# A mixture-of-experts layer: the last chunk of 512 tokens runs through all eight experts instead of being sorted

**Profiler page.** How to read it: one execution, slowest core, us unless ns; L and a number is a source line. 1 busy time by engine, 2 the same in 40 slices (tenths; PEclk the granted TensorE clock), 3 DMA queues, 4 the chain that set the end, 5 groups by cost and what they waited for, 6 DMA issues and landing times.

```text
span 752.8 us, 12176 instructions
## 1 busy us (share of the span) xinstructions
PE 564.1 (75%) x3221; PEld 498.8 (66%) x3221; DVE 456.5 (61%) x1817; ACT 238.9 (32%) x599; POOL 438.7 (58%) x449
## 2 busy tenths in 40 slices
PE   2794458583898898699997999789996879888200
PEld 2684357582687787588886887679885868777100
DVE  4675797567366777656766675746654754555322
ACT  3512141202235343344443441334432323323000
POOL 6412366635477764346775575537777762777674
PEclk9986557665699987879997897989998999999755
DMA  7298100020867543388785664298896779986322
GB/s 145 45 303 245 33 24 24 23 74 26 283 199 207 159 134 110 99 289 226 195 276 163 199 212 134 91 327 270 260 301 188 226 217 358 303 240 211 102 81 63
DMA packets 85129, 132.91 MB, mean 177 GB/s; under 512 B 14818, under 2 KB 58330, under 8 KB 85062
## 3 DMA queue, kind: packets, MB, share of 16 engines
q1 hardware_dynamic: 73062, 109.39, 47.3%
q0 software_dynamic: 11520, 22.35, 10.5%
q10 hardware_dynamic: 480, 0.41, 0.4%
HBM read 92.01 MB, written 43.75 MB: 180 GB/s over the span
## 4 chain that ended last, share of the span: by engine, by line
PE 39%; POOL 19%; DVE 14%; issue 13%; DMA 8%; SPq 3%; ACT 3%; DVEq 0%; POOLq 0%; ACTq 0%
PE gu L621 13%; POOL gat L1072 12%; PE dn L621 10%; PE mx L621 6%; POOL xbuf L1058 4%; DMA gat<-ybuf,ypos 3%; PE tr L621 3%; PE xTp L793 2%; DMA space<-in_x_dram 2%; PE gu L679 2%; DMA space<-xbuf 1%; PE tr L746 1%; DVE space L1493 1%; DVE space L1502 1%; DMA ybuf<-space 1%
## 5 line engine op out<-in xcount | busy, mean ns | idle before, releaser
L621 PE MATMUL gu<-space 128*128 128x256 f32 x912 | 247.3, 411 | 6.0 <-DVE space L1493 6.0
L1058 POOL DMA_INDIRECT xbuf<-x,pos x180 | 184.0, 1022 | 112.3 <-DVE pos L1379 59.1
L1072 POOL DMA_INDIRECT gat<-ybuf,ypos x180 | 176.3, 979 | 71.2 <-issue 55.2
L1493 DVE SCALAR_TENSOR_TENSOR space<-gu,space 128x256 f32<-128x256 f32 x228 | 108.3, 480 | 160.6 <-ACT space L949 102.6
L949 ACT ACTIVATE space<-gu,space 128x256 f32<-128x256 f32 x228 | 108.0, 474 | 296.7 <-PE gu L621 290.1
L621 PEld LDWEIGHTS gu<-space 128*128 128x128 f32 x912 | 176.1, 207 | 28.1 <-DVE space L1493 7.2
L621 PEld LDWEIGHTS dn<-space 128*128 128x128 f32 x912 | 127.2, 205 | 36.8 <-DVE space L1493 30.9
L621 PE MATMUL dn<-space 128*128 128x128 f32 x912 | 131.5, 291 | 23.0 <-DVE space L1493 23.0
L1045 POOL TENSOR_TENSOR rs<-ve,nhalf 128x8 f32<-128x8 f32 (+2 forms) x23 | 34.1, 1481 | 46.3 <-DVE ve L1294 46.0
L793 PE MATMUL xTp<-cst,space 128*128 128x128 f32 x228 | 49.3, 301 | 15.3 <-DMA space<-xbuf 15.3
L1502 DVE TENSOR_TENSOR space<-dn,space 128x256 f32<-128x256 f32 x114 | 47.3, 415 | 6.3 <-PE dn L621 3.9
(11 more groups left out here) (190 smaller groups left out, 674.8 us busy)
## 6 DMA issues: line engine op xcount, KB each, us to landing
space<-wall SPq DMA_DIRECT2D x114, 450.0 KB, 4.6
space<-xbuf SPq DMA_DIRECT2D x114, 128.0 KB
ybuf<-space SPq DMA_DIRECT2D x114, 128.0 KB
xt<-in_txt_dram SPq DMA_DIRECT2D x16, 256.0 KB, 4.0
xbuf<-zero_rows SPq DMA_DIRECT2D x4, 1024.0 KB, 11.3
xbuf<-zero_rows SPq DMA_DIRECT2D x32, 128.0 KB
out_dram<-gat SPq DMA_DIRECT2D x16, 256.0 KB
xbuf<-x,pos POOLq DMA_INDIRECT x180
```

The lines of the kernel that those rows point to most:

```text
L621: return nc.tensor.matmul(o, l, r, start=a, stop=z_)
L1058: nc.gpsimd.indirect_dma_start(out=xbuf, out_offset=bass.IndirectOffsetOnAxis(pos[0:p, c:c + 1], 0), in_=x2[n % NX2][0:p, m // 2 * D:(m // ...
L1072: nc.gpsimd.indirect_dma_start(out=gat[b][0:p, (k * W4 + j) * D:(k * W4 + j + 1) * D], out_offset=None, in_=ybuf[g], in_offset=bass.Indire ...
L1493: V.scalar_tensor_tensor(hid[q % 4], gu_ps[q % 3][:, SLOT:2 * SLOT], wts[k % NW][:, W_B + HT + t:W_B + HT + t + 1], sil[q % 3], ALU.add, A ...
```

**Timings so far.**

- median of 3 runs: 749.78 us (749.63 to 756.29)
- the profiled execution: 754.74 us, its span 752.8 us
- mean granted TensorE clock: 0.837
- TensorE matmuls busy: 564.1 us (75%)
- VectorE busy: 456.5 us (61%)
- ScalarE busy: 238.9 us (32%)
- GpSimd busy: 438.7 us (58%)

**Reference program.**

```python
logits = xf @ Wg                                   # 8 experts
topw, topi = jax.lax.top_k(logits, 2)
topw = jax.nn.softmax(topw, axis=-1)
comb = zeros((N, 8)).at[arange(N)[:, None], topi].add(topw)
gu = jnp.einsum('nd,edh->enh', xf, Wgu) + bgu[:, None, :]
g, u = jnp.split(gu, 2, axis=-1)                   # 256 hidden each
h = jax.nn.silu(g) * u
eo = jnp.einsum('enh,ehd->end', h, Wd) + bd[:, None, :]
out = jnp.einsum('end,ne->nd', eo, comb)           # d = 128
h = h_before + out
```

**Modification.** The last of the four groups holds three chunks instead of four. The last chunk is neither ranked nor scattered nor gathered: its normalised and transposed tokens, which the gate matmul reads anyway, go through each of the eight experts in two halves of 256 tokens, 16 tiles more, with the weights of the expert loaded for each tile. VectorE adds the bias of each result, multiplies it by the token's share of that expert (zero for six of the eight) and adds it to the residual in place, from which the chunk is stored at the end. The last sorted group has 19 tiles instead of 23. The gathers get other slots: those of a group run up to where the next group's begin, and those of the last group stand beside the dense tiles. Two pairs of semaphores are merged into one each.

```diff
--- before.py
+++ after.py
@@ -64,7 +64,9 @@
 SLOT = 256
 SUB = SLOT // P
 SHIFT = 8
-GROUPS = [(0, 4), (4, 12), (12, 19), (19, 23)]
+GROUPS = [(0, 4), (4, 12), (12, 19), (19, 22)]
+DENSE = CHUNKS - 1
+DENSE_TILES = E * W4 // SUB
 
 
 def width(n):
...
@@ -166,6 +168,8 @@
 def due(step, i, s):
 
     lead, slot = AT[step]
+    if step in ("rank", "place") and i + lead == DENSE:
+        return False
     return s == slot and 0 <= i + lead < CHUNKS and (step not in TEXT_STEPS or is_text(i + lead))
 
 
...
@@ -184,8 +188,11 @@
 TILE_TO = TILE_FROM[1:] + [TILE_FROM[-1] + 2 * KT[-1]]
 
 GATHER_LAG = 6
+DENSE_FROM = TILE_TO[-1]
+DENSE_TO = DENSE_FROM + HT * DENSE_TILES
 GATHER_FROM = [b + GATHER_LAG for b in TILE_TO]
-GATHER_TO = TILE_TO[1:] + [TILE_TO[-1] + GATHER_LAG + 16]
+GATHER_FROM[-1] = DENSE_FROM + GATHER_LAG + 10
+GATHER_TO = GATHER_FROM[1:] + [DENSE_TO + GATHER_LAG]
 SUM_LAG = 3
 OUT_LAG = 2
 AHEAD = 6
...
@@ -210,11 +217,12 @@
 
 UNITS_AT = by_slot([p for g in range(len(GROUPS)) for p in spread(
     [(k, t) for k in range(TILE0[g], TILE0[g + 1]) for t in range(HT)], TILE_FROM[g], TILE_TO[g])])
+DENSE_AT = by_slot(spread([(k, t) for k in range(TILES, TILES + DENSE_TILES) for t in range(HT)], DENSE_FROM, DENSE_TO))
 OPENS_AT = by_slot([(TILE_FROM[g] - 2, g) for g in range(len(GROUPS))])
 GATHER_PAIRS = [p for g, (a, b) in enumerate(GROUPS) for p in spread(
     [(n, j, k) for n in range(a, b) for j in range(width(n)) for k in range(2)], GATHER_FROM[g], GATHER_TO[g])]
 GATHERS_AT = by_slot(GATHER_PAIRS)
-COMBINES_AT = by_slot([(max(at for at, (m, j, k) in GATHER_PAIRS if m == n) + SUM_LAG, n) for n in range(CHUNKS)])
+COMBINES_AT = by_slot([(max(at for at, (m, j, k) in GATHER_PAIRS if m == n) + SUM_LAG, n) for n in range(DENSE)])
 STORES_AT = by_slot([(at + OUT_LAG, n) for at, ns in COMBINES_AT.items() for n in ns])
 assert max(STORES_AT) < ITERS * SLOTS, max(STORES_AT)
 
...
@@ -392,6 +410,7 @@
         idx8 = sb("idx8", [P, W4 * E], U32)
         gap = sb("gap", [P, W4])
         th = sb("th", [P, W4])
+        share = [sb(f"share{i}", [P, W4 * E]) for i in range(2)]
 
         gu_ps = [bank("gu0"), bank("gu1"), bank("gu2")]
         xT_ps = bank("xTp")
...
@@ -572,6 +591,11 @@
                 sp.dma_start(wts[k % NW][:, :], wall[bass.ds(e, 1), :, :].rearrange("o p c -> (o p) c")
                              ).then_inc(wts_in[k % NW], 16)
 
+            def load_expert(k):
+                e, part_of = dense_of(k)
+                wait(sp, W.y_row_ok, k - NW + 1)
+                sp.dma_start(wts[k % NW][:, :], wall[e, :, :]).then_inc(wts_in[k % NW], 16)
+
             def store_tile(k):
                 sp.wait_ge(W.y_row_ok, k + 1)
                 g = tile_group(k)
...
@@ -596,12 +620,17 @@
                         if t == 0:
                             if not any(first_of_group(m) for m in range(k + 1, k + AHEAD + 1)):
                                 load_tile(k + AHEAD)
+                            elif k + AHEAD >= TILES:
+                                load_expert(k + AHEAD)
                         else:
                             if k >= 2 and not any(first_of_group(m) for m in range(k - 1, k + 1)):
                                 store_tile(k - 2)
                             if last_of_group(k):
                                 store_tile(k - 1)
                                 store_tile(k)
+                    for k, t in dense_units(i, s):
+                        if t == 0 and k + AHEAD < TILES + DENSE_TILES:
+                            load_expert(k + AHEAD)
                     if due("text_load", i, s) and chunk_of("text_load", i) not in TEXT_AT[:NXT]:
                         load_text(chunk_of("text_load", i))
                     for g in range(len(GROUPS)):
...
@@ -612,6 +641,9 @@
                     for g in opens(i, s):
                         for k in range(AHEAD):
                             load_tile(TILE0[g] + k)
+            sp.wait_ge(W.dense_ok, DENSE_TILES)
+            sp.dma_start(out[item(DENSE), T_IMG:T, :].rearrange("(p j) d -> p j d", j=W4),
+                         h1_of(DENSE).rearrange("p (j d) -> p j d", j=W4)).then_inc(gat_out[DENSE % NG], 16)
             for m in range(CHUNKS - NG, CHUNKS):
                 sp.wait_ge(gat_out[m % NG], out_before(m))
 
...
@@ -802,6 +834,19 @@
                 for half in range(2):
                     c0 = half * HID + t * P
                     last = mm(gu_ps[q % 3][:, half * SLOT:(half + 1) * SLOT], wts[k % NW][:, c0:c0 + P], xT[k % 2], True, True)
+                last.then_inc(W.gu_ok, 1)
+
+            def dense_gate_up(k, t):
+                q = k * HT + t
+                e, part_of = dense_of(k)
+                if t == 0:
+                    pe.wait_ge(wts_in[k % NW], 16 * (k // NW + 1))
+                    pe.wait_ge(W.x2T_ok, DENSE + 1)
+                wait(pe, W.h_ok, q - 2)
+                for half in range(2):
+                    c0 = half * HID + t * P
+                    last = mm(gu_ps[q % 3][:, half * SLOT:(half + 1) * SLOT], wts[k % NW][:, c0:c0 + P],
+                              x2T[:, part_of * SLOT:(part_of + 1) * SLOT], True, True)
                 last.then_inc(W.gu_ok, 1)
 
             def down(k):
...
@@ -841,6 +886,12 @@
                                 down(k - 1)
                             if last_of_group(k):
                                 down(k)
+                    for k, t in dense_units(i, s):
+                        dense_gate_up(k, t)
+                        if t == 1 and k > TILES:
+                            down(k - 1)
+                        if t == 1 and k == TILES + DENSE_TILES - 1:
+                            down(k)
                     if due("x_T", i, s):
                         x_T(chunk_of("x_T", i))
                     if due("mix", i, s):
...
@@ -968,6 +1018,8 @@
                         silu(k, t)
                         if t == 0 and not last_of_group(k):
                             tile_keep(k + 1)
+                    for k, t in dense_units(i, s):
+                        silu(k, t)
                     if due("gate_tanh", i, s):
                         gate_tanh(chunk_of("gate_tanh", i))
                     if due("x_keep", i, s):
...
@@ -1084,7 +1136,7 @@
                         decayed_image_sums(4)
                     if due("norms", i, s):
                         norms(chunk_of("norms", i))
-                    if s in SCATTER_SLOTS and 0 <= i < CHUNKS:
+                    if s in SCATTER_SLOTS and 0 <= i < DENSE:
                         scatter(i, SCATTER_SLOTS.index(s))
                     for n, j, k in gathers(i, s):
                         gather(n, j, k)
...
@@ -1322,13 +1374,15 @@
             def routing(n):
 
                 p, w = parts(n), width(n)
-                first = n == GROUPS[group_of(n)][0]
+                first = n != DENSE and n == GROUPS[group_of(n)][0]
                 dve.wait_ge(W.idx_ok, n + 1)
                 wait(dve, W.spot_ok, n)
                 top2 = idx8[0:p, 0:w * E].rearrange("p (j e) -> p j e", e=E)[:, :, 0:2]
                 hit4 = hit[0:p, 0:w * 2 * E].rearrange("p (j k e) -> p j k e", k=2, e=E)
                 V.tensor_tensor(hit4, iota[0:p].unsqueeze(1).unsqueeze(1).to_broadcast([p, w, 2, E]),
                                 top2.unsqueeze(3).to_broadcast([p, w, 2, E]), ALU.is_equal).then_inc(W.hit_ok, 1)
+                if n == DENSE:
+                    return
                 dve.wait_ge(W.hit_ok, n + 1)
                 wait(dve, W.rank_ok, n)
                 V.tensor_tensor(mask[0:p, 0:w * E].rearrange("p (j e) -> p j e", e=E), hit4[:, :, 0, :], hit4[:, :, 1, :],
...
@@ -1353,8 +1407,20 @@
                 p, w = parts(n), width(n)
                 dve.wait_ge(W.th_ok, n + 1)
                 w0, w1 = [w2[0:p, (n * 2 + k) * W4:(n * 2 + k) * W4 + w] for k in range(2)]
-                V.tensor_scalar(w0, th[0:p, 0:w], -0.5, 0.5, ALU.mult, ALU.add).then_inc(W.w0_ok, 1)
-                V.tensor_scalar(w1, th[0:p, 0:w], 0.5, 0.5, ALU.mult, ALU.add).then_inc(W.w1_ok, 1)
+                V.tensor_scalar(w0, th[0:p, 0:w], -0.5, 0.5, ALU.mult, ALU.add).then_inc(W.w_ok, 1)
+                V.tensor_scalar(w1, th[0:p, 0:w], 0.5, 0.5, ALU.mult, ALU.add).then_inc(W.w_ok, 1)
+
+            def shares():
+
+                dve.wait_ge(W.w_ok, 2 * DENSE + 2)
+                dve.wait_ge(W.hit_ok, DENSE + 1)
+                hit4 = hit[:, :].rearrange("p (j k e) -> p j k e", k=2, e=E)
+                for k in range(2):
+                    c = (DENSE * 2 + k) * W4
+                    V.tensor_tensor(share[k][:, :].rearrange("p (j e) -> p j e", e=E), hit4[:, :, k, :],
+                                    w2[:, c:c + W4].unsqueeze(2).to_broadcast([P, W4, E]), ALU.mult).then_inc(W.share_ok, 1)
+                dve.wait_ge(W.share_ok, 2)
+                V.tensor_tensor(share[0][:, :], share[0][:, :], share[1][:, :], ALU.add).then_inc(W.share_ok, 1)
 
             def place(n):
 
...
```

(53 more changed lines are left out.)

**After the run.** Change in run time: -4.8%.

| | before | after |
|---|---|---|
| median | 752.65 us (4 runs, 749.63 to 756.29) | 715.01 us (4 runs, 712.75 to 716.95) |
| ratio | | 0.952, 95% interval 0.9457 to 0.9584 |
| span of the profiled execution | 752.8 us | 713.8 us |
| mean granted TensorE clock | 0.837 | 0.875 |
| TensorE matmuls busy | 564.1 us | 580.1 us |

The kernel became 5% faster, 38 us, where 14 us were forecast (736 us against the 749.78 us known then; the range ended at 726 us).

A forecast was written before the change was run, and what follows sets the result against it. From 632 us GpSimd's gathers were taken as the bound, TensorE nearly even: 632 - 6 + 101 + 9 = 736 us of span, plus 3 us overlap, less 3 us for timed runs. Predicted 736 us, range 726 to 746.

The forecast's parts named there:

- eight fewer save 10.1 us: From 632 us to the end: GpSimd's gathers hold the kernel; eight leave the tail, 8 x 1.265 = 10.1 us of the chain.
- divided by 88: Gathers from 632.27 to 743.62 us, 56 beside the last sorted group and 32 after: 1.265 us each.
- the 16 dense tiles would lie beside the last gathers: At the end: 30.5 us more TensorE work beside the last 24 gathers, where TensorE stood idle some 40 us.
- 6 us for the eight scatters: Before 632 us: eight scatters go, up to 10.6 us; counted as 6 us because TensorE was busy 16.23 of 20 us.
- 3 us for an imperfect overlap at the end: At the end: VectorE in program order, last dense tile and store give 3 us back.
- took 3 us off: Whole kernel: timed runs lie 3 us under the profiled span.
- The step that failed: Stretch before 632 us: only the eight scatters priced, 6 us less; no term for moved gathers and combines.
- the way to a loss: Dense tiles wait in VectorE's order until gather 56, last 24 gathers end 30 us later: about 770 us; slower 0.06.

**Why the forecast had the direction right and the size wrong.**

The measured gain was 38 us: 752.65 us became 715.01 us. It has two main causes of about the same size. About 16 us are the new slots (places in the engines' common list) of the gathers and, with them, of the combines, VectorE's sums of the gathered rows: with the first two groups' gathers ending by the old rule again, the changed kernel took 731.29 us. About 17 us are the 16 indirect DMAs that GpSimd no longer issues: the eight scatters are worth 6.6 us (721.59 us with eight like them put back), and the eight gathers at the end 10 us, read from the trace (8 x 1.25 us) and not run by itself. The rest, some 5 us, is not settled; in the trace 1.6 us of it are a shorter wait for the last sorted tiles, and 2.2 us stand before tile 35. The traces of three kernels whose lists are the same up to tile 20 reach it at 306.5 to 310.0 us, so a difference of that size comes without any change.

Point by point:

- The forecast said that the end is set by GpSimd's gathers and that eight fewer save 10.1 us. That held. From the start of the third group's first gather to that of the last one the time fell from 111.3 to 99.6 us (101 us were forecast), and 9.3 us followed, against 9.2 us before. Eight gathers are 10.0 us of this, and 1.6 us are a wait for the last sorted tiles (1.94 us before, 0.3 us after). The forecast divided by 88 where there are 87 steps between the starts, and put that wait into the mean; the gathers come each 1.25 us and not each 1.265, which hardly matters here.
- It said that the 16 dense tiles would lie beside the last gathers, where TensorE had stood idle. That held: without any dense tile the kernel took 714.23 us against 715.01 us. Some 45 us of matmuls beside the gathers cost nothing that could be measured.
- It counted 6 us for the eight scatters out of at most 10.6 us, since GpSimd issued almost without a break from 600 to 620 us. The changed kernel with eight such DMAs put back was 6.6 us slower, but the agreement is luck. From 618.5 us on, GpSimd in the kernel before stood 13.75 us until the group's last tiles were stored; eight scatters less would, by this, have made that wait longer and no more (not run by itself). Only in the changed kernel is the wait down to 3.2 us, and scatters cost what goes beyond it.
- It added 3 us for an imperfect overlap at the end. There was no such cost. It also took 3 us off because the median known then lay that much under the profiled span; with a fourth run the median is 752.65 us, next to the span of 752.8 us. The two terms cancel.
- The step that failed: it gave the new slots of gathers and combines no term at all, though the diff moves them. The forecast took the stretch before 632 us as the same work at GpSimd's pace, less eight scatters, and had the third group's first gather about 6 us earlier. It came 27.4 us earlier (632.27 to 604.90 us): 10.3 us from the 20 tiles from tile 35 on, where no DMA went, and 13.9 us from tile 70 on, the rest in smaller differences.
- It named VectorE's waits in program order only as the way to a loss. In the kernel before they were already a cost, and the change took much of it away. The loss that it described, gathers held up behind late dense tiles, did not come: without the dense tiles the time is the same.

How the slots cost time is shown in one place in full. In the kernel before, VectorE stood 3.02 us at the second chunk's combine, until the gather had landed. What stands behind the combine in its list, the products of the next tile and the scatter positions of the next chunk, stood with it; TensorE was idle for 3.52 us and GpSimd for 5.66 us. TensorE's granted clock then fell from 2.4 to 1.2 GHz for 13.7 us. The 20 tiles around this place took 100.4 us, and 90.1 us in the changed kernel, where the positions come ahead of the combine. Two runs bear this out on the kernel before. With the gathers' ends alone changed, the same tiles took 90.4 us and the kernel 739.24 us. With the gathers untouched and each combine three slots later, they took 90.8 us and the kernel 728.34 us, 25 us faster with every indirect DMA still there. And with the old ends put back into the changed kernel, waits of 3.05, 3.54 and 5.69 us came back at the same place, and the tiles took 100.1 us. Over all seven kernels with a trace they took 100 us where this combine stands at slot 256 (two kernels) and 90 to 91 us where it stands at 259 (five). So in this stretch the places in VectorE's list cause it, and not GpSimd's load.

The Trainium skill says under "PSUM — Partial Sum Buffer", section "Engine vs sequencer instructions", that the queues of ScalarE, VectorE and GpSimd are "strict FIFO". The trace agrees: a tile's product whose last input ScalarE had ready at 401.74 us stood behind a combine, for which VectorE waited 3.02 us until 402.85 us, and ran at 405.07 us. On the clock, the Trainium skill says under "TensorE: Matmul & The Clock Gate", section "What's actually happening", that "the default state is throttled, and activity releases the throttle". The trace agrees here as well: the granted clock fell to 1.2 GHz after TensorE had stood 3.52 us, and eight matmuls that took 1.16 us ahead of that took 2.08 us behind it.

What stays open: how the 10 us of those 20 tiles divide between idle time and low clock was not run separately (the windows show 3.7 us less idle and 6.6 us less busy time for the same 480 matmuls). Nor is it shown why the stretch from tile 70 to the third group's first gather takes 7.7 us longer with the old ends in the changed kernel, while on the kernel before the new ends alone took 0.5 us off it. The diff moves something else there: the last group is complete one chunk earlier, so the 35 tiles of the third group stand in 48 slots instead of 64, and the second group's gathers and combines are drawn together with them. No run took that back by itself, so its share of the gain is open. With each combine three slots later on the kernel before, this stretch became 5.1 us shorter though VectorE waited longer at its combines, 9.9 us instead of 6.3 us; the account of the first stretch does not simply carry over. Shares of retiming and of DMAs were measured each against the changed kernel and need not add up on the kernel before: the new ends alone gave 13.5 us there.

**What to carry to other kernels.**

When a diff moves an operation in a list that an engine takes in order, price the move itself: look in the trace for waits at that operation, and for what stands behind it on the same engine. A short wait of an engine that looks half idle (VectorE was busy 61%) can go with a loss several times as long, here 3.02 us with 10 us, if the engine feeds both TensorE and the engine that it waits for. The sum of such waits is no measure of it: 25 us were gained while the waits at combines from 320 to 640 us stayed at 11 to 12 us. Work that is added beside a stretch set by another engine is worth checking by taking it out: here 45 us of matmuls were free.

**What the runs showed that was not expected.**

One wait of 3.02 us on VectorE went with 10 us more for the 20 tiles around it; behind it GpSimd stood 5.66 us and TensorE ran 13.7 us at 1.2 GHz. And moving only the combines by three slots, one number of the kernel before, gave 25 us, two thirds of the gain of the whole change.
